# A tail order of its own for the software pipeline, with matmuls on zeros between TensorE's steps

**Profiler page.** The page is one execution under the profiler, slowest core; times in us unless marked ns, Lnnn a source line. Parts: engine busy times, 40 slices in busy tenths (PEclk is TensorE's granted clock), DMA queues, the critical chain, the costliest instruction groups (busy, mean ns, idle before and its releaser), DMA issues.

```text
span 915.9 us, 19416 instructions
## 1 busy us (share of the span) xinstructions
PE 843.8 (92%) x6528; PEld 659.9 (72%) x6528; DVE 586.3 (64%) x1376; ACT 422.8 (46%) x833; POOL 350.9 (38%) x512
## 2 busy tenths in 40 slices
PE   2588999999999999999888899989999999999997
PEld 2465666666666666666554679879899899999996
DVE  5256778888888888888762455455445555555454
ACT  1123556665656666565555244434344344444442
POOL 4111015443445434344334244544543343433331
PEclk8577999999999999999777899999999999999999
DMA  6122322212222121333020234333434544444442
GB/s 206 29 65 78 79 80 55 59 60 69 81 79 75 43 72 55 80 80 80 13 75 3 81 124 140 126 113 126 140 129 139 183 138 137 137 138 139 140 146 89
DMA packets 62226, 88.91 MB, mean 97 GB/s; under 512 B 7296, under 2 KB 42320, under 8 KB 62160
## 3 DMA queue, kind: packets, MB, share of 16 engines
q1 hardware_dynamic: 62128, 88.03, 31.4%
q0 software_dynamic: 32, 0.02, 0.0%
HBM read 59.23 MB, written 2.38 MB: 67 GB/s over the span
## 4 chain that ended last, share of the span: by engine, by line
PE 82%; DVE 7%; ACT 3%; issue 3%; DMA 2%; POOL 2%; SPq 1%; DVEq 0%; ACTq 0%; POOLq 0%
PE bank L1079 21%; PE bank L1067 19%; PE bank L1010 7%; PE bank L919 4%; PE bank L933 3%; PE bank L889 3%; PE bank L969 3%; PE bank L910 3%; PE bank L900 2%; PE bank L954 2%; PE bank L980 2%; PE bank L1018 2%; PE bank L986 1%; PE bank L962 1%; DVE xnegmax L735 1%
## 5 line engine op out<-in xcount | busy, mean ns | idle before, releaser
L1079 PE MATMUL bank<-Q,K 128*128 128x256 f32 x1088 | 201.7, 283 | 4.9 <-DVE XQK L833 4.7
L810 DVE SCALAR_TENSOR_TENSOR xprobs<-bank,probs 128x512 f32<-128x512 f32 x136 | 93.9, 691 | 172.1 <-PE bank L1067 159.1
L1079 PEld LDWEIGHTS bank<-Q,K 128*128 128x128 f32 x1088 | 177.6, 191 | 18.5 <-issue 5.3
L589 ACT ACTIVATE K<-xprobs 128x512 fp32r<-128x512 f32 x136 | 86.1, 633 | 204.5 <-DVE xprobs L810 204.4
L735 DVE TENSOR_REDUCE xnegmax<-bank 128x2 f32<-128x512 f32 x256 | 167.2, 680 | 16.5 <-PE bank L910 16.5
L539 ACT ACTIVATE xprobs<-bank 128x512 f32<-128x512 f32 x256 | 140.7, 596 | 62.0 <-PE bank L919 60.0
L1079 PE MATMUL bank<-Q,XQK 128*128 128x256 f32 x544 | 153.9, 283 | 0.0
L1067 PE MATMUL bank<-x_hi,Q 128*128 128x512 f32 x544 | 150.1, 397 | 3.9 <-DVE logits L799 1.1
L452 POOL TENSOR_TENSOR root_gates<-gates,exponents 128x8 f32<-128x8 f32 x64 | 106.8, 1678 | 81.8 <-DVE gates L686 81.8
L467 POOL CAST Q<-w_sb 128x256 fp32r<-128x256 f32 x136 | 54.6, 401 | 211.8 <-PE bank L1079 206.3
L833 DVE TENSOR_TENSOR XQK<-xprobs,K 128x512 fp32r<-128x512 f32 x136 | 109.6, 806 | 10.1 <-ACT xprobs L590 10.1
(11 more groups left out here) (129 smaller groups left out, 1144.0 us busy)
## 6 DMA issues: line engine op xcount, KB each, us to landing
probs<-gates_dram SPq DMA_DIRECT2D x68, 512.0 KB, 4.0
w_sb<-experts SPq DMA_DIRECT2D x68, 256.0 KB, 2.7
XQK<-xqk_parts SPq DMA_DIRECT2D x48, 256.0 KB, 2.5
K<-qk_hi SPq DMA_DIRECT2D x32, 128.0 KB, 3.5
Q<-qk_hi SPq DMA_DIRECT2D x64, 64.0 KB, 3.3
ctx<-ctx_in SPq DMA_DIRECT2D x16, 128.0 KB, 2.1
K<-qk_lo SPq DMA_DIRECT2D x16, 128.0 KB, 3.3
Q<-qk_lo SPq DMA_DIRECT2D x32, 64.0 KB, 2.7
```

Of the source, the lines that this page charges most:

```text
L589: nc.scalar.activation(act2_hi[u].bitcast(F32R), act1[u], ACT.Square).then_inc(act2_hi_done, 1)
L810: nc.vector.scalar_tensor_tensor(out=act1[u], in0=bank[4 + u][:], scalar=0.0, in1=groot[side][:, blk, :], op0=ALU.max, op1=ALU.mult).then_ ...
L1079: mm = pe.matmul(bank[tile // 2][:, (tile % 2) * D:(tile % 2 + 1) * D], r(a[u][:, t * P:(t + 1) * P]), r(w[side][:, 2:4, :]), start=False, ...
```

**Old kernel.**

- measured: 916.45 us (916.32 to 918.98, 3 runs)
- profiled execution: time, span: 918.34 us, 915.9 us
- PE busy (matmul): 843.8 us (92%)
- DVE busy: 586.3 us (64%)
- ACT busy: 422.8 us (46%)
- POOL busy: 350.9 us (38%)

**Task.**

```python
x = x + attn(layernorm(x), wq, bq, wk, bk, wv, bv, wo, bo)          # softmax over 128 keys, 16 heads
x = x + xattn(layernorm(x), ctx, ctx, Wq, bq, Wk, bk, Wv, bv, Wo, bo)  # 16 heads, 256 x 256 scores each
x = x + ffn(layernorm(x), Wr, br, W1, W2, Ws1, Ws2)
# ffn: s = sigmoid(xf @ Wr.T + br); best 4 of 8 groups, best 6 experts, weights s/sum(s)*2.5
#      sum over experts of gate * (square(relu(xf @ w1.T)) @ w2.T), plus the shared expert
```

**Patch.** The turns from the 16th on (counted from 0) no longer follow the common lists. Each engine gets a written list for them, all in one, in which `#12` names the batch. Of the zeros it keeps 9 `warm` steps and adds 61: 34 more `warm` (100 to 133) and 27 `late` (134 to 160), which write to the first score bank once the last batch's `x1c` maxima are taken. Turns 16 to 19 had 32 `warm` steps before. The clearing of banks 0 to 3 for the experts moves from behind `xnorm 1 #15` to behind `xpv 3 #15`, and VectorE's first gated ReLU from behind `y #15` and the statistics after it to behind `xnorm 1 #15`.

```diff
+LAST_TURNS = 16
+LAST_ORDER = {
+    "PE": """
+    x1c 9 #12, pv 0 #13, pv 1 #13, pv 2 #13, pv 3 #13, x1c 10 #12, x2c 8 #11, x2c 9 #11, norm #13, x1c 11 #12,
...
+    x3T #11, p1 3 #15, xattnT #12, logits #11, x2c 0 #13, x2c 1 #13, y #12, warm 100 #15, warm 101 #15, x1c 0 #14,
+    x1c 1 #14, x2c 2 #13, x1c 2 #14, x2c 3 #13, mT #15, warm 102 #15, warm 103 #15, x2c 4 #13, x1c 3 #14, x2c 5 #13,
+    xpv 0 #13, x2c 6 #13, x1c 4 #14, x2c 7 #13, x1c 5 #14, p2 0 #15, p2 1 #15, xpv 1 #13, p2 2 #15, p2 3 #15,
+    pv 0 #15, x1c 6 #14, x1c 7 #14, x2c 8 #13, pv 1 #15, pv 2 #15, pv 3 #15, x2c 9 #13, x2c 10 #13, x1c 8 #14,
+    norm #15, warm 104 #15, warm 105 #15, x2c 11 #13, x1c 9 #14, x1c 10 #14, warm 106 #15, warm 107 #15, attnT #15,
+    warm 108 #15, warm 109 #15, x2c 12 #13, x1c 11 #14, x2c 13 #13, wo #15, warm 110 #15, warm 111 #15, x1c 12 #14,
+    x2c 14 #13, x1c 13 #14, x2c 15 #13, x1c 14 #14, warm 112 #15, warm 113 #15, warm 114 #15, warm 115 #15,
+    x1c 15 #14, gT #11, xqk #15, xpv 2 #13, xpv 3 #13, xv #14, xmT #14, warm 116 #15, warm 117 #15, xnorm 0 #13,
+    warm 118 #15, warm 119 #15, warm 120 #15, xnorm 1 #13, x3T #12, warm 121 #15, warm 122 #15, warm 123 #15,
+    warm 124 #15, logits #12, xattnT #13, warm 125 #15, warm 126 #15, warm 127 #15, warm 128 #15, warm 129 #15,
+    x2c 0 #14, x2c 1 #14, y #13, warm 130 #15, warm 131 #15, x1c 0 #15, x2c 2 #14, x1c 1 #15, x1c 2 #15, x2c 3 #14,
+    warm 132 #15, warm 133 #15, x2c 4 #14, x2c 5 #14, x1c 3 #15, x1c 4 #15, x2c 6 #14, x1c 5 #15, x2c 7 #14,
+    xpv 0 #14, x1c 6 #15, x2c 8 #14, x2c 9 #14, x1c 7 #15, xpv 1 #14, x1c 8 #15, x2c 10 #14, x1c 9 #15, x1c 10 #15,
+    x2c 11 #14, x2c 12 #14, x1c 11 #15, x1c 12 #15, x2c 13 #14, x1c 13 #15, x2c 14 #14, x1c 14 #15, x2c 15 #14,
+    x1c 15 #15, xpv 2 #14, gT #12, xmT #15, xpv 3 #14, late 134 #15, xv #15, late 135 #15, late 136 #15,
+    late 137 #15, late 138 #15, xnorm 0 #14, xnorm 1 #14, late 139 #15, late 140 #15, x3T #13, late 141 #15,
+    late 142 #15, x2c 0 #15, x2c 1 #15, logits #13, xattnT #14, late 143 #15, x2c 2 #15, x2c 3 #15, late 144 #15,
+    late 145 #15, x2c 4 #15, x2c 5 #15, late 146 #15, late 147 #15, x2c 6 #15, x2c 7 #15, late 148 #15, late 149 #15,
+    x2c 8 #15, x2c 9 #15, late 150 #15, late 151 #15, x2c 10 #15, x2c 11 #15, xpv 0 #15, late 152 #15, late 153 #15,
+    x2c 12 #15, x2c 13 #15, xpv 1 #15, late 154 #15, late 155 #15, x2c 14 #15, x2c 15 #15, xpv 2 #15, late 156 #15,
+    late 157 #15, xpv 3 #15, late 158 #15, gT #13, y #14, late 159 #15, late 160 #15, xnorm 0 #15, xnorm 1 #15,
+    xattnT #15, y #15
+    """,
+    "DVE": """
...
+    x1c 15 #15, ln3s #13, ln3a #13, xmT #15, ln3b #13, xrsum 0 #14, xnorm 0 #14, xrsum 1 #14, xnorm 1 #14,
+    logits #13, gates 0 #13, gates 1 #13, gates 2 #13, gates 3 #13, gates 4 #13, gates 5 #13, gates 6 #13,
+    gates 7 #13, gates 8 #13, gates 9 #13, gates 10 #13, gates 11 #13, gates 12 #13, gates 13 #13, gates 14 #13,
+    gates 15 #13, y #14, xrsum 0 #15, xnorm 0 #15, xrsum 1 #15, xnorm 1 #15, y #15
+    """,
...
+    xmT #15, xpv 3 #14, xv #15, x3T #13, x2c 0 #15, x2c 1 #15, logits #13, x2c 2 #15, x2c 3 #15, x2c 4 #15,
+    x2c 5 #15, x2c 6 #15, x2c 7 #15, x2c 8 #15, x2c 9 #15, x2c 10 #15, x2c 11 #15, xattnT #14, x2c 12 #15,
+    x2c 13 #15, xpv 1 #15, x2c 14 #15, x2c 15 #15, xpv 3 #15, gT #13, xattnT #15
+    """,
...
 def parse(text):
     for step in text.replace("\n", " ").split(","):
-        step, _, lag = step.strip().partition(" @")
+        step, _, lag = step.strip().replace("#", "@").partition(" @")
         name, _, n = step.partition(" ")
         yield name, int(n or 0), int(lag)
 
 
 ORDER = {engine: list(parse(text)) for engine, text in ORDER.items()}
+LAST_ORDER = {engine: list(parse(text)) for engine, text in LAST_ORDER.items()}
 
 
 def decoder_layer(nc, x, ctx_in, wqkv, qk_bias, v_bias, wo, bo, xw, xqk_bias, xv_bias, xbo, wr, br, experts, eye,
@@ -79,11 +171,10 @@
     def has(name, b):
         return 0 <= b < B - (LATE if name in ROUTING else 0)
 
-    TURNS = 1 + max(B - 1 - (LATE if name in ROUTING else 0) + lag for steps in ORDER.values() for name, _, lag in steps)
-
     def turns(engine):
-        for it in range(TURNS):
+        for it in range(LAST_TURNS):
             yield it, [(name, n, it - lag) for name, n, lag in ORDER[engine] if has(name, it - lag)]
+        yield LAST_TURNS, LAST_ORDER[engine]
 
 
     KINDS = {"p1": "score", "x1c": "score", "p2": "exp", "x2c": "exp"}
@@ -95,7 +186,7 @@
     RING = {"score": 3, "exp": 2, "A": 1, "B": 1, "pv": 1}
 
     def fill_of(name, n):
-        if name in ("p1", "x1c", "p2", "x2c", "warm"):
+        if name in ("p1", "x1c", "p2", "x2c", "warm", "late"):
             return name, n
         if name == "xnorm":
             return f"xnorm{n}", 0
@@ -108,6 +199,8 @@
     for _, steps in turns("PE"):
         for name, n, b in steps:
             fill = fill_of(name, n) + (b,)
+            if name == "late":
+                continue
             if name == "warm":
                 filled_before[fill] = fills["pv"][-1] if fills["pv"] else None
             elif fill not in bank_of:
@@ -843,8 +936,8 @@
                         clear(1)
                     if (name, n, b) == ("xnorm", 1, B - 1):
                         dve.wait_ge(xpv_in, 4 * B)
+                        gated_relu(0, 0)
             step(late[0], "ln3s")
-            gated_relu(0, 0)
             step(late[0], "ln3a")
             step(late[0], "ln3b")
             elementwise(0)
@@ -967,6 +1060,10 @@
                         pe.wait_ge(consts_set, 2)
                     bank_free(pe, b, name, n)
                     pe.matmul(pv_bank[:], zeros[:, 0:P], zeros[:], start=True, stop=True)
+                elif name == "late":
+
+                    after(pe, x1c_max, b, 16, 15)
+                    pe.matmul(score_ring[0][:], zeros[:, 0:P], zeros[:], start=True, stop=True)
                 elif name == "attnT":
                     after(pe, attn_done, b)
                     bank_free(pe, b, "attnT")
@@ -1102,10 +1199,11 @@
                         pe.wait_ge(loaded_w, 10 * 16)
                         pe.wait_ge(consts_set, 1)
                     step(b, name, n)
+                    if (name, n, b) == ("xpv", 3, B - 1):
+                        pe.wait_ge(consts_set, 2)
+                        clear(range(4))
                     if (name, n, b) == ("xnorm", 1, B - 1):
-                        pe.wait_ge(consts_set, 2)
                         pe.wait_ge(xpv_copied, 2 * B)
-                        clear(range(4))
                         hidden(0, 0, 0)
                     elif (name, b) == ("xattnT", B - 1):
                         hidden(0, 1, 0)
```

More of the change, by code:

```diff
@@ L50 @@
 }
+LAST_TURNS = 16
+LAST_ORDER = {
+    "PE": """
+    x1c 9 #12, pv 0 #13, pv 1 #13, pv 2 #13, pv 3 #13, x1c 10 #12, x2c 8 #11, x2c 9 #11, norm #13, x1c 11 #12,
+    x1c 12 #12, x2c 10 #11, x1c 13 #12, warm 0 #12, attnT #13, x2c 11 #11, x2c 12 #11, x1c 14 #12, wo #13,
+    x1c 15 #12, x2c 13 #11, v #14, x2c 14 #11, x2c 15 #11, warm 1 #12, xqk #13, xpv 2 #11, xpv 3 #11, gT #9,
+    p1 0 #14, xmT #12, xv #12, p1 1 #14, warm 2 #12, xnorm 0 #11, p1 2 #14, xnorm 1 #11, x3T #10, p1 3 #14,
+    warm 3 #12, logits #10, xattnT #11, warm 4 #12, x2c 0 #12, x2c 1 #12, y #11, xT #15, warm 5 #12, x2c 2 #12,
+    x1c 0 #13, x1c 1 #13, x1c 2 #13, x2c 3 #12, warm 6 #12, mT #14, warm 7 #12, x2c 4 #12, x1c 3 #13, x2c 5 #12,
+    xpv 0 #12, x2c 6 #12, x2c 7 #12, x1c 4 #13, x1c 5 #13, x1c 6 #13, qk 0 #15, p2 0 #14, qk 1 #15, p2 1 #14,
+    qk 2 #15, qk 3 #15, p2 2 #14, p2 3 #14, xpv 1 #12, x1c 7 #13, x1c 8 #13, x1c 9 #13, pv 0 #14, pv 1 #14, pv 2 #14,
+    pv 3 #14, x1c 10 #13, x2c 8 #12, x2c 9 #12, norm #14, x1c 11 #13, x1c 12 #13, x2c 10 #12, x1c 13 #13, warm 0 #13,
+    attnT #14, x2c 11 #12, x2c 12 #12, x1c 14 #13, wo #14, x1c 15 #13, x2c 13 #12, xpv 2 #12, x2c 14 #12, x2c 15 #12,
+    xqk #14, v #15, xpv 3 #12, gT #10, p1 0 #15, xmT #13, xv #13, p1 1 #15, xnorm 0 #12, xnorm 1 #12, p1 2 #15,
+    x3T #11, p1 3 #15, xattnT #12, logits #11, x2c 0 #13, x2c 1 #13, y #12, warm 100 #15, warm 101 #15, x1c 0 #14,
+    x1c 1 #14, x2c 2 #13, x1c 2 #14, x2c 3 #13, mT #15, warm 102 #15, warm 103 #15, x2c 4 #13, x1c 3 #14, x2c 5 #13,
+    xpv 0 #13, x2c 6 #13, x1c 4 #14, x2c 7 #13, x1c 5 #14, p2 0 #15, p2 1 #15, xpv 1 #13, p2 2 #15, p2 3 #15,
+    pv 0 #15, x1c 6 #14, x1c 7 #14, x2c 8 #13, pv 1 #15, pv 2 #15, pv 3 #15, x2c 9 #13, x2c 10 #13, x1c 8 #14,
+    norm #15, warm 104 #15, warm 105 #15, x2c 11 #13, x1c 9 #14, x1c 10 #14, warm 106 #15, warm 107 #15, attnT #15,
+    warm 108 #15, warm 109 #15, x2c 12 #13, x1c 11 #14, x2c 13 #13, wo #15, warm 110 #15, warm 111 #15, x1c 12 #14,
+    x2c 14 #13, x1c 13 #14, x2c 15 #13, x1c 14 #14, warm 112 #15, warm 113 #15, warm 114 #15, warm 115 #15,
+    x1c 15 #14, gT #11, xqk #15, xpv 2 #13, xpv 3 #13, xv #14, xmT #14, warm 116 #15, warm 117 #15, xnorm 0 #13,
```

(66 more changed lines are left out.)

**After the run.** Faster: a run takes 1.1% less time than it did.

The changed kernel takes 905.9 us (901.29 to 908.01, 4 runs) against 916.38 us (912.02 to 918.98, 4 runs) for the kernel before: a ratio of 0.989, interval 0.9856 to 0.9924. The profiled execution after took 901.29 us with a span of 898.9 us; it is the fastest of the four, and the other three have a lower granted clock over their span (0.968 to 0.973 against 0.978), without a trace that shows where.

The account below looks back on a forecast made before the run. The prediction took the rewritten turns to run mostly through TensorE, losing time to its clock and short gaps; 9 us from the clock plus 2.5 us from the closer order, 11.5 us, gave 905 us, range 898 to 912 us.

Parts of the forecast that it names:

- TensorE's granted clock: Last three stretches before the expert loop: clock costs 13.6 us together; zeros return about two thirds, 9 us.
- closer order: Last cross-attention steps overlap more tightly, giving 2.5 us.
- the clock was a loss in this stretch: Last three stretches before the expert loop: the clock costs 3.3, 4.4 and 5.9 us; zeros keep TensorE busy.
- The source named for it: Score steps of the last batch start ahead of the router's steps: chiefly the source of the 2.5 us.
- the last stretch as the largest return of the clock: Last stretch before the expert loop: 18.00 us at clock 0.62, a clock cost of 5.9 us.
- the zeros' price: Rewritten turns: 38 extra matmuls on zeros cost up to about 11 us, but the gaps hold 9.2 us.
- The strongest way to the other side: Rewritten turns: clock falls anyway, 38 zeros cost 18 us less 9 us of gaps, giving 925 us; slower, chance 0.07.
- the tail's gain reaches the end: Expert loop, bound by TensorE, shifts with the tail, so the end moves by the same 11.5 us.

Follow-up runs that it names:

- second placing: Old order with zeros added in turns 17 to 20, turn 19's score-step zeros as 11 singles, against the kernel before: 912.64 us, ratio 0.9976.

**Why the prediction was right, and which steps of it missed.**

The forecast was 905 us, faster with chance 0.87, from two sources: 9 us from TensorE's granted clock, which zeros in its gaps would keep up, and 2.5 us from a closer order. The time is 905.9 us against 916.38 us.

**The main cause: zeros that hold TensorE's clock give more than half of the gain, and the new lists by themselves the rest.** With the new lists and none of the 61 zeros the kernel took 911.61 us against 916.41 us, and the tail (from the gate transpose of batch 9 to the experts' second product) 110.6 us instead of 116.1 us. With the first 34 of the zeros added it took 904.39 us, and the tail 102.6 us. So the new lists alone give 4.8 us and those zeros on top of them another 7.2 us, by the medians; all 61 zeros give 5.7 us (905.9 us). The 4.8 us are not the order's alone: this kernel also lacks 22 of the old zeros behind batch 13's row-maximum transpose, where zeros took 2.8 us of the chain before, and it has the clearing of the banks and VectorE's first gated ReLU moved; no run separates these. Zeros in the old order gave little: 915.35 us against 916.41 us, and in a second placing, which held the clock at 1.00 through the profiled tail, 912.64 us against 915.31 us (ratio 0.9976, interval 0.9949 to 1.0002); neither is clear of no change. In the second placing zeros took 5.8 us of the chain in the tail's last stretch (behind batch 15's row-maximum transpose), against 2.2 us in the changed kernel. So whether the zeros need the new order, or only a better placing in the old one, is not shown.

**Right: the clock was a loss in this stretch, and zeros in short gaps recover it.** Between the row-maximum transposes of batches 13 and 14 the kernel before took 30.11 us at a granted clock of 0.83. Zeros alone, in the old order, brought this to 26.12 us at 1.00; the new lists without zeros only to 29.18 us at 0.82; the whole change to 25.92 us at 1.00. Here the gain is the clock.

**Missed in size: the closer order, put at 2.5 us.** The new lists without the added zeros gave 5.5 us of tail and 4.8 us of the median while the clock still fell. The source named for it was one of three. The forecast put the gain chiefly on the first score steps of the last batch running ahead of the router's. They begin 5.1 us after that batch's row-maximum transpose before, 5.0 us after it with the whole change, and 4.3 us after it with the 27 late zeros left out, although 1.0 us of moved products with XV then stands ahead of them. So this source is real, and the late zeros take 0.7 us of it back. The forecast left out two other places. The stretch from batch 14's transpose to batch 15's took 24.48 us at a clock of 0.79 before, 21.90 us at only 0.65 with the new lists alone, and 19.68 us with the whole change. In the old order with zeros, at 1.00, it took 26.13 us, 3.0 us of them zeros on the chain: even with those counted off, 23.1 us. About 1.5 us of the difference is work moved out of the stretch, so some 1.9 us are left to the order there. The second place lies behind the last products with XV: from their end to the experts' first matmul it was 4.3 us before and 2.6 us with the new lists alone. The four matmuls that clear the banks, 1.7 us of the chain before, stand there ahead of the transposes, where TensorE had waited 0.8 us for ScalarE.

**Missed: the last stretch as the largest return of the clock.** The forecast counted 5.9 us of clock loss just ahead of the expert loop, more than in any stretch before it, and took two thirds of the total back. The 27 late zeros stand there, and they bring no gain that shows. With them left out the kernel took 904.39 us (902.77 to 907.61), with them 905.9 us (901.29 to 908.01). The last stretch took 29.81 us at a clock of 0.83 without them and 30.15 us at 1.00 with them. Pairs of ScalarE's exponentials, 1.1 us long, come every 1.48 us at half clock and every 1.32 us at full clock there; late zeros ahead of the first of them cost 0.7 us. With the late zeros the last XV products still end 0.8 us earlier (18.9 against 19.7 us into the stretch), but behind them TensorE waits 0.6 us for GpSimd's roots of the gates, which began only when the gates were ready and between which GpSimd did 3.5 us of other work. The forecast itself said that a faster clock only makes idle time where exponentials set the pace; it did not take this out where it was most so.

**Right: the zeros' price stays small where there are gaps.** Four zeros took 1.04 us at full clock, so 38 more come to about 10 us. On the chain from batch 13's row-maximum transpose to the tail's end zeros took 5.9 us after and 2.8 us before, about 3 us more (the clearing not counted); the tail fell by 13.0 us in spite of them. The strongest way to the other side, a clock that falls in spite of the zeros, happened in no stretch of the changed kernel's profile; it happened when zeros were set in the old order, where one stretch grew from 24.48 to 27.88 us at a clock of 0.83, and with the new lists and the 27 late zeros alone, where the last stretch took 34.57 us at 0.80 against 32.12 us without any added zeros.

**Right: the tail's gain reaches the end.** Behind the first matmul of the experts' second product both executions take 398.8 us.

The sum came out near the median because the new lists' own share was put too low (2.5 us, measured 4.8 us) and the clock's return too high (9 us, where the 61 zeros brought 5.7 us): two errors that nearly cancel, which is luck.

**What to carry to other kernels.**

Count the clock's loss only where TensorE's own work is the chain: the last stretch here, paced by ScalarE and GpSimd, gave nothing back when its clock rose from 0.83 to 1.00. Zeros paid in short gaps where the chain was TensorE's; look in the trace at whether each lies in idle time, since zeros on the chain took 3 us of one stretch in one trial here. Try the order and the filling apart and together: the new lists alone gave 4.8 us and zeros alone at most 2.7 us, both together 12.0 us at best. And when an order changes, list what else changes with it, such as older zeros left out or a clearing moved.

**What the runs showed that was not expected.**

In the kernel before, the granted clock fell from 1.00 to about half behind two gaps of 0.66 and 0.45 us. In the steady turns gaps of 0.25 to 0.36 us stand in every turn, and the clock stays at 1.00. A single gap did not make the difference: the changed kernel keeps the first of the two, and has a longer one further on, in stretches whose clock is 1.00.

```profile
434.92 0.74 PE L993 MATMUL bank<-Q,K 128*128 128x256 f32 x4 [0.65 <-DMA Q<-max_rows]
...
456.93 0.51 PE L1012 MATMUL bank<-XQK 32*128 32x256 f32 x4 [1.50 <-DMA XQK<-xmax_rows]
```

The same TensorE steps, between the row-maximum transposes of batches 13 and 14, took 29.18 us at a clock of 0.82 in one kernel and 32.88 us at 0.64 in another that differs only later (27 late zeros). So one profile says little about how much a falling clock costs. The Trainium skill, page "TensorE: Matmul & The Clock Gate", section "What's actually happening", says that the number of matmuls that run at the lower clock at a kernel's start differs from run to run. The two stretches show a like spread in mid-kernel, though between two kernels.
